# New orders of work on four engines in the attention stage of a two-layer decoder

**Profiler page.** How to read it: one execution, slowest core, us unless ns; L and a number is a source line. 1 busy time by engine, 2 the same in 40 slices (tenths; PEclk the granted TensorE clock), 3 DMA queues, 4 the chain that set the end, 5 groups by cost and what they waited for, 6 DMA issues and landing times.

```text
span 431.3 us, 8741 instructions
## 1 busy us (share of the span) xinstructions
PE 282.9 (66%) x2979; PEld 218.2 (51%) x2979; DVE 290.0 (67%) x1331; ACT 174.7 (41%) x333; POOL 193.4 (45%) x266
## 2 busy tenths in 40 slices
PE   0879797779977625888405774887678563874332
PEld 0557565557755424677402462775567552663101
DVE  2275776685486377701075459999999999346786
ACT  1446455545644102222102573656557642231431
POOL 6015556566677207765404234665467444101001
PEclk9985557555555555899855656656676585555655
DMA  7920000000010101245120000000000000000001
GB/s 232 303 85 2 2 1 4 0 2 2 2 27 26 44 6 33 89 133 169 47 97 0 1 2 2 3 2 0 0 0 0 0 1 0 2 2 1 0 0 49
DMA packets 12563, 14.75 MB, mean 34 GB/s; under 512 B 2607, under 2 KB 9369, under 8 KB 12403
## 3 DMA queue, kind: packets, MB, share of 16 engines
q1 hardware_dynamic: 11507, 12.44, 9.3%
q0 software_dynamic: 1024, 1.89, 1.3%
HBM read 10.86 MB, written 3.67 MB: 34 GB/s over the span
## 4 chain that ended last, share of the span: by engine, by line
DVE 45%; PE 31%; issue 9%; ACT 5%; POOL 5%; DMA 4%; SPq 1%; DVEq 0%; POOLq 0%; ACTq 0%
DVE hT L1698 12%; DVE best L1696 9%; PE bank L878 4%; PE bank L891 3%; PE bank L670 3%; POOL parts_all L472 3%; PE bank L671 3%; PE bank L714 2%; DVE max L1386 2%; PE bank L827 2%; DMA wa<-pack_a 2%; PE bank L923 2%; DVE got_all L1363 2%; PE bank L658 1%; DVE h_max L1806 1%
## 5 line engine op out<-in xcount | busy, mean ns | idle before, releaser
L472 POOL TENSOR_TENSOR parts_all<-probs_all 128x512 bf16<-128x512 f32 (+1 forms) x32 | 32.4, 1040 | 31.6 <-ACT probs_all L1134 31.6
L1386 DVE TENSOR_REDUCE max<-bank 128x4 bf16<-128x512 f32 (+1 forms) x64 | 34.4, 583 | 15.1 <-PE bank L689 15.0
L1698 DVE MATCH_REPLACE8 hT<-best,hT 128x96 f32<-128x96 f32 x192 | 44.0, 242 | 0.0
L472 POOL TENSOR_TENSOR parts_all<-probs_odd 128x512 bf16<-128x512 f32 (+1 forms) x32 | 32.5, 1039 | 14.9 <-ACT probs_odd L1134 14.9
L986 PE MATMUL bank<-wa,kept 128*96 128x128 f32 x64 | 13.7, 385 | 30.7 <-DVE kept L1708 30.7
L1696 DVE MAX8 best<-hT 128x8 f32<-128x96 f32 x192 | 32.9, 243 | 0.0
L519 POOL TENSOR_TENSOR rstd<-var,neg_half 128x4 f32<-128x4 f32 x8 | 8.2, 1028 | 50.8 <-DVE var L1619 50.8
L995 PE MATMUL bank<-vw,hid 96*32 96x17 f32 x512 | 24.3, 216 | 5.5 <-ACT hid L1263 5.5
L995 PEld LDWEIGHTS bank<-vw,hid 96*32 96x32 f32 x512 | 23.4, 155 | 8.7 <-ACT hid L1263 8.7
L1134 ACT ACTIVATE probs_all<-bank 128x512 f32<-128x512 f32 (+1 forms) x32 | 17.3, 591 | 25.7 <-PE bank L714 25.3
L986 PEld LDWEIGHTS bank<-wa,kept 128*96 128x96 f32 x64 | 10.2, 174 | 32.9 <-DVE kept L1708 32.5
(11 more groups left out here) (315 smaller groups left out, 860.9 us busy)
## 6 DMA issues: line engine op xcount, KB each, us to landing
w_in<-w SPq DMA_DIRECT2D x16, 256.0 KB
wb<-pack_b SPq DMA_DIRECT2D x1, 1405.5 KB, 7.9
y_dram<-x3T_all SPq DMA_DIRECT2D x2, 512.0 KB, 9.7
xb_dram<-x_all SPq DMA_DIRECT2D x16, 64.0 KB, 1.6
got_all<-y_dram SPq DMA_DIRECT2D x2, 512.0 KB, 4.3
wa<-pack_a SPq DMA_DIRECT2D x1, 776.0 KB, 7.6
wa<-pack_a SPq DMA_DIRECT2D x1, 641.5 KB, 4.1
x_all<-x_rows SPq DMA_DIRECT2D x1, 512.0 KB, 6.3
```

Source lines behind the costliest of these rows:

```text
L472: g.tensor_tensor(p_low[p][j][0:job.K], probs[p][j][0:job.K], p_high[p][j][0:job.K], ALU.subtract).then_inc(S("probs_ready"), 1)
L1386: v.tensor_reduce(maxes[p][:, :, 32 * j + MAXROW], bank[j % 2][:, 0:G * job.K].rearrange("q (g k) -> q g k", g=G), AX.X, ALU.max).then_inc ...
L1698: step = v.match_replace(work[p][:, i, :], best[p][:, r, i, :], src[:, i, :], TAKEN)
```

**Starting point.**

- median of 3 runs: 435.51 us (431.94 to 435.99)
- the profiled execution, its time and its span: 433.09 us, 431.3 us
- busy share of the span: TensorE, VectorE, ScalarE, GpSimd: 66%, 67%, 41%, 45%
- TensorE's granted clock, 30 to 60 us, share of full speed: 0.50
- attention stages, roughly: 20 to 150 us

**Reference program.**

```python
# self-attention, 16 heads of 8
q, k, v = (x @ Wq.T), (x @ Wk.T), (x @ Wv.T)          # each reshaped to (B, S, H, Hd)
energy = jnp.einsum('bqhd,bkhd->bhqk', q, k)
attn = jax.nn.softmax(energy / jnp.sqrt(jnp.float32(D)), axis=-1)
out = jnp.einsum('bhqk,bkhd->bqhd', attn, v).reshape(B, S, D)
# cross-attention to 77 context rows, 16 heads of 8
scores = jnp.einsum('bhqd,bhkd->bhqk', qh, kh) / np.sqrt(D_HIDDEN)
attn = jnp.einsum('bhqk,bhkd->bhqd', jax.nn.softmax(scores, axis=-1), vh)
y = jnp.einsum('bsd,de->bse', concat, Wo) + bo
# the layer
x = _layernorm(x + self_attention(x))
x = _layernorm(x + cross_attention(x, ctx_1024))
```

**Change tried.** Only orders within a stage change; every operation stays. GpSimd makes the low parts of the first sequence's probabilities before the power of the self-attention's layer norm. TensorE weighs the first two rows of heads and makes the next scores ahead of the selection of queries, and turns the second sequence's maxima ahead of the last weighing. ScalarE copies the selected queries out after the second sequence's first exponentials. VectorE lowers both sequences' queries, then normalises `z`, and then adds the parts and divides.

```diff
@@ GpSimd, stage(z, x, y, w)
-                if z and z.a == "self":
-                    power(z)
                 if x:
                     low_probs(x, 0)
-                if z and z.a == "cross":
+                if z:
                     power(z)
                 if x:
                     low_probs(x, 1)
@@ TensorE, stage(z, x, y, w)
                 if y:
                     max_scores(y, 0, 2)
-                if w:
-                    select(w, "q")
                 if x:
                     weigh(x, 0, 0)
                     exp_scores(x, 1, 0)
+                if w:
+                    select(w, "q")
                 if y:
                     max_scores(y, 1, 0)
...
                 if y:
                     turn_maxes(y, 0, w)
+                    turn_maxes(y, 1, w)
                 if x:
                     weigh(x, 1, 2)
-                if y:
-                    turn_maxes(y, 1, w)
@@ ScalarE, stage(z, x, y, w)
                 if x:
                     exps_of(x, 0, 2)
-                if w:
-                    keep_parts(w, "q")
                 if x:
                     exps_of(x, 1, 0)
                 if w:
+                    keep_parts(w, "q")
                     keep_parts(w, "k")
@@ VectorE, stage(z, x, y, w)
                 if y:
                     row_maxes(y, 0, 0)
-                if z and z.a == "self":
-                    layernorm_apply(z)
                 if w:
                     low_parts(w, "k")
                     low_parts(w, "q")
...
                     row_maxes(y, 1, 2)
-                if z and z.a == "cross":
+                    lower_queries(y, 0)
+                    lower_queries(y, 1)
+                if z:
                     layernorm_apply(z)
-                if y:
-                    lower_queries(y, 0)
                 if x:
                     add_parts(x, 1)
                     divide(x)
-                if y:
-                    lower_queries(y, 1)
                 if x and x.a == "self":
                     self_sum(x)
                     row_stats(x)
```

**After the run.** The kernel now needs 1.3% more time.

| | before | after |
|---|---|---|
| median of 10 runs | 435.52 us (431.94 to 439.04) | 440.61 us (438.66 to 442.82) |
| ratio to before | 1 | 1.0133, 95% interval 1.0100 to 1.0166 |
| span of the traced execution | 431.3 us | 440.2 us |

The change is slower by 1.0 to 1.7%; the forecast was 1.6% faster. A kernel's time is the median of all its runs, while the ratios and their intervals leave out runs more than 1.5% above the fastest of the same kernel, so that a ratio can differ a little from that of two medians. The two traced executions lie further apart than the medians: the one of the kernel before took 433.09 us, 2.4 under its median, and the one of the changed kernel 441.99 us, 1.4 over.

A forecast was written before the change was run, and what follows sets the result against it. The prediction took a VectorE-TensorE loop of about 15.1 us to bound the attention stages; 1.6 us in each of four stages plus about 1 us beside them, some 7.5 us, was to give 428.5 us, range 423.5 to 434.

The forecast's parts named there:

- Where the time is bound: Steady attention stages: no engine is full; a loop from VectorE to TensorE and back, about 15.1 us long, sets the time.
- The normalisation gets cheaper: VectorE, self-attention stages: moved to where GpSimd has just finished subtracting, a pair falls from about 1.9 to 0.7 us.
- the 7.5 us counted: Attention stages: 1.6 us gained in each of four, about 1 us together for the stage before and the one after.
- An early GpSimd costs nothing elsewhere: GpSimd begins the first half's low probabilities some 2.5 us sooner; a cost beside its subtractions was counted only for the normalisation.
- An earlier second lowering lets the next projection start about 0.6 us sooner: VectorE's earlier second lowering frees the work banks and lets compaction start about 0.6 us sooner.
- Weighing and scores fall into the selection's wait: TensorE: about 0.9 us of work falls into its 1.46 us wait for low parts, part lost to banks freed late.
- The moves add up: Attention stages: gains from normalisation, earlier lowering and weighing were counted together as 1.6 us in each of four stages.
- The rival that was named: Selection waits for GpSimd's subtractions and ScalarE's exponentials; 1 us lost in each of six stages, 441 us; slower by over 1%: 0.08.
- The periods beside the four gain about 1 us: The stage before the four self-attention stages and the one after gain about 1 us together.
- The rest is untouched: Kernel outside the attention stages: about 285 us, taken to stay the same.

**Why the prediction was wrong.**

The main cause of the outcome is the cost of GpSimd's early start, some 5.3 us (439.1 against 433.8 us in two kernels that differ in it alone), which the forecast put at nothing outside the normalisation. The words used here: a period runs from the first lowering in a stage, in which VectorE takes the row maxima off the queries, to that in the next stage; the selection is TensorE's spreading of the projected queries to the heads, and the weighing its sum of values by probabilities. The four periods named below are those that normalise a self-attention or lead to it, 61.99 us in all before and 61.99 and 64.65 us in two traces of the changed kernel, where 6.4 us were to be gained.

**Where the time is bound: right.** The stages are a loop between VectorE and TensorE, and the way from the lowering to the selection of queries is one part of it. In the third period of three kernels with the weighing behind the selection, the selection started 6.17, 7.43 and 8.30 us after the lowering, and the period was 13.85, 15.11 and 15.98 us: each time 7.68 us more. With the weighing ahead of the selection the rest is shorter, 6.79 and 6.83 us in two traces of the changed kernel (9.16 + 6.79 = 15.95) and 6.40 us with that move alone (7.53 + 6.40 = 13.93), so a later selection is no loss by itself.

**The normalisation gets cheaper: right, with two slips.** It was to fall from about 1.9 to 0.7 us a pair once it ran where GpSimd had finished; it measured 0.59 to 0.60 us for the four self-attention jobs. But GpSimd's power was said to be on the chain of waits in all four periods, and before the change it was on it only in the third and fourth; in the first two the chain went through row maxima straight to 1.69 and 1.67 us of normalisation. And the 7.5 us counted, taken off 435.5 us, give 428.0 us and not the 428.5 forecast.

**An early GpSimd costs nothing elsewhere: wrong, and this is the main cause.** The prediction let GpSimd subtract some 2.5 us sooner and counted its cost only where the normalisation had been. But that stretch then held VectorE's division, sum and the addition of epsilon. In one stage they took 0.95, 1.14 and 1.05 us in place of 0.42, 0.42 and 0.17. The collision moved from one operation to three, though not everywhere: in the first trace of the changed kernel the sum took 1.14 or 1.15 us in all four periods, the division 0.71 to 0.96 us in three, and the addition of epsilon 1.05 us in one. Two kernels that differ in GpSimd's order alone show the price: with VectorE's new order and the selection in its old place, the kernel took 433.8 us where GpSimd waited for the statistics as before, and 439.1 us where it started at once. The four periods were 57.03 and 63.63 us. The gain of 5 us that VectorE's new order brings there (61.99 us before) is more than spent.

The Trainium skill, page "SBUF — State Buffer", section "Who interferes with whom", says that a VectorE instruction with two inputs in SBUF contends with a GpSimd instruction that reads SBUF. The trace agrees: division and sum have two such inputs and rose from 0.42 to 0.95 and 1.14 us. The same section says that a tensor_reduce does not contend on trn2; the trace agrees as far as it goes, with the row maxima at 0.86 us beside GpSimd's subtraction and without it, but these read PSUM and are no test for an input in SBUF.

**An earlier second lowering lets the next projection start about 0.6 us sooner: right, and not enough.** In the second and third period TensorE's first step of it came 1.93 and 2.14 us after the lowering, against 2.59 us before. The selection came later all the same.

**Weighing and scores fall into the selection's wait: wrong in this change.** The wait of 1.46 us was there because the normalisation stood before the low parts (the remainders of the projected queries and keys that the selection needs). With the normalisation moved away, one wait was counted twice. TensorE then waits for the row maxima instead (2.69 us in one stage), and weighing and scores lie between them and the selection, which starts 9.16 us after the lowering, against 8.30 us with the selection put back in front. What this costs ahead of the selection it saves behind it: the periods were 15.95 and 15.98 us. In the kernel before, where the normalisation stays, the same move alone put the selection only 0.10 us later and took the third period from 15.11 to 13.93 us. The four periods were 58.89 us in place of 61.99, but two traces of the changed kernel already differ by 2.66 us there, and the time of 434.5 us is within what can be told from no change.

**The moves add up: wrong.** Behind VectorE's new order, a weighing ahead of the selection needs an early GpSimd. With only GpSimd put back, the three operations ran at their old lengths, but the selection stood behind GpSimd's power and two subtractions, 8.37 us after the lowering. The kernel took 439.1 us, a ratio to before of 1.0052 (0.9993 to 1.0112) where the changed kernel, beside the same runs, had 1.0113 (1.0067 to 1.0159): some of the loss may have come back, and not all of it. The rival that was named, 441 us by a selection held back by GpSimd's subtractions and ScalarE's exponentials, describes this kernel better than the change. In the changed kernel the trace shows TensorE held by VectorE's row maxima, so that the rival met the time is luck.

**The periods beside the four gain about 1 us: wrong.** The one before them took 13.68 us at a granted clock of 0.51, and 14.16 us at 0.50 in the changed kernel; in the second trace it was 11.04 us, but at full clock, so that it cannot be compared. The one after them, the first with a cross-attention to normalise or lead to it, grew from 15.82 to 16.50 and 16.25 us. The next one, for which nothing was counted, grew most, from 10.44 to 11.97 and 12.19 us; together these two took 26.26 us before and 28.47 and 28.44 us after. They grew to 28.60 us with VectorE's order and the earlier turning of maxima alone. There the division was pushed behind both lowerings and the normalisation, into GpSimd's subtractions, and took 0.98 instead of 0.42 us. In the second of the two periods TensorE's output projection waited 1.82 us for it and started 1.88 us later after the lowering than before, while that period grew by 1.75 us. With the division put back ahead of the second lowering, the two were still 28.68 us, since the normalisation then collided instead (1.54 us). What lengthens the first of the two was not separated.

**The rest is untouched: open.** Some 285 us behind the attention stage were taken as fixed. Two traces of the changed kernel show 286.4 and 285.9 us there, the one of before 282.3 us; but with the weighing moved alone, in a kernel that was not slower, it was also 285.9 us, and over the eight traces, all with the same code there, it runs from 282.3 to 286.4. It arises before the experts' results are summed: that sum began 69.5 us behind the attention stage in the trace of before (218.50 - 149.01), 73.3 us behind it in the first of the changed kernel (227.13 - 153.84), and 70.0 to 73.3 us in the others. The two traced executions are 8.9 us apart and the medians 5.1, so a good part of this difference need not be in the medians at all. The attention periods explain 2.2 to 4.8 us of the 5.1 to 5.8 us by which the medians differ; how much of the rest belongs to the change, and how, is not settled.

**What to carry to other kernels.**

An engine that is let go earlier is a cost on whatever runs beside it: before freeing it, look at which operations of its neighbour will then lie in that stretch, and price them at the length they have beside it (0.95 and 1.14 us here in place of 0.42). A wait can be filled once only; if one move takes away what caused it, the next move has nothing to fill. Work moved from behind a step to its front can delay the step and shorten what follows by as much, so the whole period is what counts. Of several reorderings that each look good, measure them one by one and in pairs.

**What the hardware showed that was not expected.**

Even a tiny VectorE operation can pay in full: the addition of epsilon to 128x2 values took 1.05 us where it met GpSimd's subtractions (of 1.04 us each) and 0.17 us otherwise. The subtractions lost little: the pair that met division and sum took 2.22 us, the next pair 2.04 us.

TensorE's clock falls from full to half (2.4 to 1.2 GHz) at a time that the program does not fix. The row of granted clocks in the page, one digit for 11 us, of the changed kernel in its two traces:

```profile
PEclk9955566566565555879966556578855685555555
```

```profile
PEclk9989665555555555698956558668665685555555
```

The instructions are the same, yet the third and fourth slices are at half clock in the first and near full in the second. The period that ends with the second stage's lowering took 14.16 us at a granted clock of 0.50 in the first and 11.04 us at 1.00 in the second, and that lowering came 3.4 us later in the first (44.89 against 41.47 us). One trace of each kernel would have put this down to the change.
